# Last node update of a graph network: the bias of three of ten columns enters PSUM through TensorE, and VectorE finishes them from PSUM

### What does this kernel compute?

```python
h = jnp.maximum(_layernorm(x, axis=-1), 0.0)
...
agg = jax.ops.segment_sum(w[:, None] * xn, row, num_segments=n)
deg = jax.ops.segment_sum(jnp.ones_like(mask), row, num_segments=n)
out_emb = jnp.where((deg > 0)[:, None], 0.5 * x + 0.5 * agg, x)
return jax.nn.relu(out_emb @ Wl + bl)
...
x = x + _L1_gnn_ref(h, edge_index, ...)
```

### Which lines change?

For the first group of each full chunk, 39 times, the bias no longer comes in as VectorE's addend. Once, at the head of VectorE's stream, three copies lay the bias row three times side by side on one partition (`bias_row`, 384 values). TensorE, whose stream waits for these copies before its first work in the stage, starts the group with one product of a row of ones (one partition, 128 columns) and `bias_row`, 384 wide, into `ps_y`; the three products with `wl` then accumulate on it. VectorE's `finish` for this group becomes one instruction that reads `ps_y`, takes the maximum with zero and adds the residual straight into `x1`, and `settle` handles only the seven remaining columns. The other three groups and the tail chunk are as before.

```diff
+    bias_row = m.sb("no_bias_row", [1, NGROUP, D])
+    row_done = m.sem("no_row_done")
...
+    def straight(ch, g):
+
+        return g == 0 and ch.parts == P
...
                 v.wait_ge(mul_done, q + 1)
+                if straight(ch, g):
+                    x = x1[ch.buf][:, j:j + n, 0:D]
+                    v.scalar_tensor_tensor(out=x, in0=ps_y[b][:, 0:n * D].rearrange("p (j f) -> p j f", j=n), scalar=0.0,
+                                           in1=x, op0=ALU.max, op1=ALU.add).then_inc(y_done, 1)
+                    return
...
+            for j in range(NGROUP):
+                ins = v.tensor_copy(bias_row[:, j, :], k.bl[0:1, :])
+            ins.then_inc(row_done, 1)
+
             def settle(ch):

-                x = x1[ch.buf][0:ch.parts, 0:ch.tiles, 0:D]
+                js = slice(NGROUP if straight(ch, 0) else 0, ch.tiles)
+                x = x1[ch.buf][0:ch.parts, js, 0:D]
                 v.wait_ge(y_done, ch.c * NGROUPS + ch.groups())
-                v.scalar_tensor_tensor(out=x, in0=total[ch.buf][0:ch.parts, 0:ch.tiles, 0:D], scalar=0.0, in1=x,
+                v.scalar_tensor_tensor(out=x, in0=total[ch.buf][0:ch.parts, js, 0:D], scalar=0.0, in1=x,
                                        op0=ALU.max, op1=ALU.add).then_inc(res_done, 1)
...
                 wait_past(pe, y_done, q - 1)
+                if straight(ch, g):
+                    pe.matmul(ps_y[b][:, 0:n * D], k.ones[0:1, :], bias_row[:, :, :].rearrange("p j f -> p (j f)"),
+                              start=True, stop=False)
                 for i in range(n):
                     y = ps_y[b][0:p, i * D:(i + 1) * D]
-                    ins = pe.matmul(y, turned[b][:, i, 0:p], k.wl[:, :], start=True, stop=True)
+                    ins = pe.matmul(y, turned[b][:, i, 0:p], k.wl[:, :], start=not straight(ch, g),
+                                    stop=i == n - 1 or not straight(ch, g))
...
+            pe.wait_ge(row_done, 1)
             node_chunks(pe, body, lead=1, buffers=NB_OUT)
```

### What does the profiler show before the change?

The page is one execution under the profiler, slowest core; times in us unless marked ns, Lnnn a source line. Parts: engine busy times, 40 slices in busy tenths (PEclk is TensorE's granted clock), DMA queues, the critical chain, the costliest instruction groups (busy, mean ns, idle before and its releaser), DMA issues. The chain is left out here.

```text
span 3074.4 us, 35833 instructions
## 1 busy us (share of the span) xinstructions
PE 1280.0 (42%) x8254; PEld 1171.7 (38%) x8254; DVE 1940.0 (63%) x5784; ACT 1195.0 (39%) x2708; POOL 2165.9 (70%) x1973
## 2 busy tenths in 40 slices
PE   5888887122212212112245334433433433430666
PEld 5877877112211211111244323323333332330555
DVE  7777775887787676767566444444553544431999
ACT  5877775333333333333222212112112211201887
POOL 6777776777777777777778888888888888864000
PEclk9888896556555565555567656656656665665999
DMA  7999996435444444444343333333334444434996
GB/s 239 334 317 309 326 320 234 153 134 170 132 132 132 152 149 133 133 132 131 114 82 61 61 62 62 62 62 62 61 62 77 77 82 79 78 35 95 299 342 207
DMA packets 332517, 452.13 MB, mean 147 GB/s; under 512 B 43207, under 2 KB 272129, under 8 KB 327391
## 3 DMA queue, kind: packets, MB, share of 16 engines
q1 hardware_dynamic: 216542, 312.63, 30.3%
q0 software_dynamic: 113088, 137.57, 23.2%
q10 hardware_dynamic: 2752, 0.60, 0.1%
HBM read 209.19 MB, written 261.01 MB: 153 GB/s over the span
## 5 line engine op out<-in xcount | busy, mean ns | idle before, releaser
L1518 POOL DMA_INDIRECT sums<-me_out,me_to x392 | 634.4, 1618 | 150.8 <-issue 109.7
L1510 POOL DMA_INDIRECT me_prod<-node_pairs,me_at x392 | 389.1, 993 | 121.6 <-issue 118.5
L1114 POOL DMA_INDIRECT node_pairs<-at_out,put_at x392 | 387.8, 989 | 119.4 <-issue 119.1
L282 POOL DMA_INDIRECT at_src<-by_src,src_at x392 | 374.8, 956 | 132.1 <-issue 130.0
L705 POOL DMA_INDIRECT dst_rows<-in_x_dram,in_dst_at x392 | 373.9, 954 | 128.3 <-issue 115.8
L1400 PE MATMUL at_ps_t<-ident,at_h 128*128 128x128 f32 x392 | 101.4, 403 | 760.9 <-ACT at_h L1373 668.5
L1400 PEld LDWEIGHTS at_ps_t<-ident,at_h 128*128 128x128 f32 x392 | 71.3, 211 | 777.3 <-ACT at_h L1373 776.9
L1726 PE MATMUL me_ps_q<-w_dst,me_turned 128*128 128x128 f32 x784 | 141.6, 344 | 364.1 <-DVE me_prod L1641 364.1
L1582 DVE SCALAR_TENSOR_TENSOR me_same<-me_ps_r,me_keys,upto 128x128 f32<-128x128 f32 x392 | 115.3, 348 | 268.0 <-PE me_ps_r L1702 268.0
L1726 PEld LDWEIGHTS me_ps_q<-w_dst,me_turned 128*128 128x128 f32 x784 | 130.5, 254 | 373.9 <-issue 368.8
L1737 PE MATMUL me_ps_v<-me_msg,me_same 128*128 128x130 f32 x784 | 170.9, 349 | 202.4 <-DVE me_msg L1654 202.4
(11 more groups left out here) (258 smaller groups left out, 4540.0 us busy)
## 6 DMA issues: line engine op xcount, KB each, us to landing
node_pairs<-pair_rows SPq DMA_DIRECT2D x39, 1300.0 KB, 7.0
at_dst<-by_dst SPq DMA_DIRECT2D x28, 924.0 KB, 7.8
by_src<-src_rows SPq DMA_DIRECT2D x39, 660.0 KB, 4.1
by_dst<-dst_rows SPq DMA_DIRECT2D x39, 660.0 KB, 9.5
sums<-blank SPq DMA_DIRECT2D x28, 910.0 KB, 5.8
no_total<-sums SPq DMA_DIRECT2D x39, 650.0 KB, 7.2
h_rev<-at_h SPq DMA_DIRECT2D x28, 896.0 KB, 3.8
me_h<-h_rev SPq DMA_DIRECT2D x196, 128.0 KB, 2.1
```

Source lines behind the costliest of these rows:

```text
L282: pool.indirect_dma_start(self.rows[b][:, j, :], None, by_src[:, :], bass.IndirectOffsetOnAxis(self.at[b][:, j:j + 1], 0)).then_inc(self.p ...
L1114: pool.indirect_dma_start(pairs[:, :], bass.IndirectOffsetOnAxis(put_at[b][:, j:j + 1], 0), out_rows[b][:, j, :], None, bounds_check=N - 1 ...
L1510: pool.indirect_dma_start(prod[b][:, j, :], None, halves[:, :], bass.IndirectOffsetOnAxis(at_in[b][:, j:j + 1], 0)).then_inc(picked[b], 16)
L1518: pool.indirect_dma_start(sums[:, :], bass.IndirectOffsetOnAxis(at_out[b][:, i:i + 1], 0), out[b][:, i, :], None, compute_op=ALU.add).then ...
```

### How fast was the old version?

| | |
|---|---|
| median of 3 runs | 3078.49 us (3076.74 to 3087.93) |
| profiled execution, its own time | 3076.18 us |
| its span | 3074.4 us |
| busy over the whole span | PE 42%, DVE 63%, ACT 39%, POOL 70% |
| busy per 20 us at 2960 to 2980 us | PE 13.71, DVE 19.90, ACT 17.25, POOL 0 |
| L1791, `mix` | 391 instructions, 115.4 us busy, 346 ns each |
| L1800, `finish` | 157 instructions, 74.3 us busy, 474 ns each |
| L1808, `settle` | 40 instructions, 58.5 us busy, 1463 ns each |

### What happened to the run time?

Run time stayed within half a per cent, down by 0.38%.

The changed kernel takes 3066.86 us in the median of 8 runs (3065.51 to 3074.45); the kernel before took 3077.82 us in 8 runs beside it (3076.74 to 3087.93). The ratio is 0.9962, with an interval of 0.9952 to 0.9971: 11 us, faster by 0.4%, and so within 0.5% of before. The same program timed again on another chip gave 0.9954 (0.9939 to 0.9968), with medians of 3069.04 and 3084.90 us. The forecast was 3064 us in a range of 3059 to 3075, and the case within 0.5% of before had the greatest chance, 0.62.

What follows compares the result with a forecast made beforehand. VectorE was taken to bound the last stage at 5.93 us a chunk. Settle's 15.7 us less 0.3 for the new finish and 1.4 at the head gave 14.0 us saved, 3064 us against the median, range 3059 to 3075.

Steps and rivals of the forecast that it cites:

- Settle: VectorE's settle loses three of ten columns, 0.402 us in each of 39 full chunks, 15.7 us in all.
- The new finish: VectorE's first finish per chunk, now scalar-tensor-tensor out of PSUM: 0.008 us more each, 0.3 us in all, ends 0 and 6.0.
- Rival (b): VectorE's new finish instruction is dearer, 0.13 us more each, 5 us in all, giving 3069 us; chance 0.08.
- The wide product: TensorE's added 384-column product per chunk takes 0.74 us, between 0.25 and 1.38, hidden in the steady part.
- rival (c): TensorE's wide product becomes the bound, slower by over 0.5% from 2.26 us; at 2.7 us the kernel takes 3111; chance 0.04.
- the slack: First group's products are ready 1.87 us before VectorE wants them; the shorter settle takes 0.40, leaving 1.47 us.
- The head: At the stage's start VectorE waits for TensorE at clock 0.50, so the wide product costs 1.4 us once; lower end 0.3.
- The copies: Three bias copies at the head of VectorE's stream cost nothing, covered by 77.00 us idle; uncovered, 0.6 us once.
- ScalarE: ScalarE's work is 5.24 us a chunk, 0.30 us under the new 5.54 us pace, so close to the bound but not it.
- The transfers: Loads run ahead, the last landing 16.9 us before use; 4.6 us left even if transfers gain nothing, so nothing charged.
- Rival (a): DMA transfers set the pace and VectorE waits before its scales, so the gain is mostly given back: 3076 us; chance 0.08.
- The sum: Whole kernel: 15.7 - 0.3 - 1.4 = 14.0 us saved, giving 3064 us; gain between 8.3 and 15.4 us.

Runs made afterwards that it cites:

- VectorE's part alone: Changed kernel without the wide product, so the bias is missing from the first three columns of each full chunk: stage 232.2 us, ratio 0.9950 to the kernel before.
- the product alone: Changed kernel with a row of zeros as the wide product's bias, finish and settle as in the kernel before: stage 249.7 us, ratio 1.0007 to the kernel before.

### Why the prediction held, and where it missed

- **The bound and the pace.** VectorE alone, 5.93 us a chunk, going to 5.54: measured 5.53, VectorE at 19.86 to 19.90 of 20.
- **Settle.** 0.402 us a chunk from two shapes of one instruction: 1493 - 1093 = 0.400 us. VectorE's part alone saved 16.0 us where 15.7 less 0.3 was the term; the difference is about what the stage repeats to.
- **The new finish.** 0.008 us more was charged; it takes the same 0.42 us as the old one in its place. Its mean of 507 ns lies below the 545 that were forecast, since the 538 of the earlier trace rows is a mean over three places, and the old one took 0.50 us in this one. Rival (b) is out.
- **The wide product.** Charged 0.74 us, inside ends of 0.25 and 1.38; measured 0.81 us in the steady part. The price came from products on 128 partitions, and there the same product in the same place takes 0.72. The single partition, which only rival (c) named, is what it left out; the slack hid the miss. TensorE's loads of weights (LDWEIGHTS) show what goes with the difference. Changed kernel, then six columns on 128 partitions, both for the first group:

```profile
2932.51 0.29 PEld L1896 LDWEIGHTS no_ps_y<-no_bias_row,ones 1*128 1x128 f32 x2 [0.67 <-ACT no_turned L1863]
2933.35 0.74 PEld L1900 LDWEIGHTS no_ps_y<-wl,no_turned 128*128 128x128 f32 x6 [0.55 <-issue]
```

```profile
2958.72 0.30 PEld L1898 LDWEIGHTS no_ps_y<-no_bias_row,no_share 128*128 128x128 f32 x2 [0.39 <-ACT no_turned L1865]
2959.16 0.96 PEld L1902 LDWEIGHTS no_ps_y<-wl,no_turned 128*128 128x128 f32 x6
```

  In the first the weights of the next product wait 0.55 us, until the product on one partition is through; in the second they load beside it, 0.32 us ahead of the product that uses them.
- **The head.** 1.4 us charged, 1.4 us measured by the product alone. The agreement is in part luck: the product held TensorE 1.57 us there, where 1.34 was worked out, and VectorE's first wait grew by as much. But two later waits of the first chunk, 0.15 and 0.25 us in the kernel before, fell away.
- **The copies.** The term, nothing, held; the cover named for it did not. VectorE is not idle inside the stage for 77 us: the copies start at 2830.35, when the stage's block opens with the first loads, and what hides them is the 3.41 us that VectorE then still waits for the first load.
- **ScalarE.** 5.24 us of work a chunk was too much: with six columns in bfloat16 it does the same instructions at a pace of 5.13 us, busy 20.00 of 20. Its idle time with the change is 0.18 us a chunk, not 0.3 (5.3 us in 29 chunks). It did not bound here, as forecast, but recorded idle time was not a measure of all that it had to spare.
- **The transfers.** Charged nothing, with 4.6 us left even if they gained nothing. They gained little: the last load was issued 199.0 us into the stage before and 195.3 us with the change. Issue, landing and use in the changed kernel:

```profile
3025.60 2.36 SPq L1780 DMA_DIRECT2D no_total<-sums  x1
...
DMA to landing us min/median/max: 3.9/7.2/12.5
...
3045.29 0.15 DVE L1835 SCALAR_TENSOR_TENSOR no_small<-no_total,no_x 80x2 f32<-80x2 f32 x1
```

  At the latest it landed at 3038.1, 7.2 us before its use; 16.9 us had been there. Rival (a) is out for this change, and six columns met it for some 2 us. The Trainium skill ("DMA: Bandwidth & Descriptors", Specifications) puts a core's share of HBM at about 358 GB/s. This trace goes past that figure: 361 GB/s over 20 us with the change, with loads and stores mixed, and 359 in the kernel before when it was profiled again. So the measurement decides, and 5.55 us was no floor.
- **The sum.** 14.0 us forecast. The stage shows 14.3 (mean of two profiles of each kernel), the medians 11.0 us on one chip and 15.9 us on another. The spread lies ahead of the stage, as the table shows for single executions; whether it explains all of the 3 us in the first medians was not shown. The forecast had named the spread of the runs, but not that it comes from stages the change does not touch.
- **Rival (c), the slower side**, needed 1.87 us of product to break even. One product needed 0.81, so it stayed far from that. On 128 partitions the slack of 1.47 us is confirmed to 0.02 us. On one partition the price of 39 us for each further microsecond is too low: the 0.63 to 0.66 us by which three products there overran 1.47 us while the clock was up would be about 25 us, and 68 were paid.

### What carries over to other kernels?

Where one engine is full, cost an edit by what it takes off that engine, and look at the others only for how much later they may be; the slack read off two timelines held to a few hundredths of a microsecond. Measure a stage from an event inside the program, not only the program: it repeated to half a microsecond while the median moved by several. Before work is put on TensorE because it has time, check with what operands it runs: the same product on all partitions was cheaper and went with a full clock, and six columns were a gain there where on one partition they were none.

### What was not expected of the hardware?

- With products on one partition TensorE's clock fell while the engine was busy. In windows of 10 us of the steady part, with TensorE busy 9.3 us or more, the granted clock went down to 0.83 with two such products a chunk and to 0.66 with three. It stayed at 1.00 with one, and with two or three on 128 partitions. With four shorter ones in bfloat16 it was 1.00 in the steady part, but took 28 us of the stage to rise, where 128 partitions took 17.
- A float32 product of 384 columns holds TensorE 0.81 us on one partition and 0.72 us on 128 in the same place, right behind an idle time, and 0.83 and 0.64 us right behind other work. On 128 partitions the next weights load beside it, on one only after it.
